# Cross-attention and experts on one core: all queries ahead of the attention, and a last batch filled with the output projection

## The chip, the cores and the metric

The kernel runs on 1 core of a Trainium2 chip. The metric is the device time of one execution in microseconds; the kernel before took 1449.58 us (median of 3 runs, 1445.87 to 1450.39). The engines that matter are TensorE (PE, matrix products and transposes), VectorE (DVE), ScalarE (ACT), GpSimd (POOL) and the DMA queues, most of them issued by SyncE (SP). Each engine works through its own instructions in the order in which they are written, and waits for others through semaphores.

## The reference

Sixteen batches of 112 tokens (1792 rows of width 512) attend to 375 context rows each, with 16 query heads in 4 groups over 4 key/value heads of width 128, then go through a router, a shared expert and 8 routed experts. Cut to what matters here:

```python
b, s, _ = hidden_states.shape          # 16, 112, 512 ; encoder 16, 375, 512
q = (layernorm(x) @ Wq + bq)           # 512 -> 16 heads x 128
k = (encoder @ Wk + bk); v = (encoder @ Wv + bv)     # 512 -> 4 heads x 128
q = rmsnorm(q, qn_w); k = rmsnorm(k, kn_w)           # over each head's 128
scores = einsum('bhsd,bhed->bhse', q, k) / sqrt(128) + mask
probs = softmax(scores, axis=-1)
out = einsum('bhse,bhed->bhsd', probs, v)
x = x + out @ Wo
...
x = x + (shared expert + the expert that the router chose)(layernorm(x))
```

## The kernel before

Every matrix operand is float32 held as a high part and a low part, so that a product is three matmuls (hi·hi, lo·hi, hi·lo; `products`, L281). ACT makes the high part by a cast, DVE the low part by a subtraction, and both read the same source, mostly a PSUM bank.

The work is in three phases. Attention is a loop of slots: a slot is one batch and one group of four heads (64 slots), and `run` (L287) unrolls it from b = -1, so that the slots of a batch also compute the keys, values and queries of what comes next. In a slot, PE (`slot`, L1323) projects the next slot's queries into qv_ps (12 products of 512 columns, 112 rows each), computes four scores (376 columns), four more groups of products for K or V of the next batch into k_ps, P times V of the slot before, and transposes the query and P. DVE takes the maximum of each score bank with the mask (L1169, a custom operation written as ISA in the lists of instructions), negates the four maxima together, adds the biases, scales, and makes the low parts; ACT squares queries and keys for the rms norm, takes the exponentials and makes the high parts; POOL computes the inverse roots (L1014 for queries, L1017 for keys) and scales the keys (L1019). K, V and Q each work out of one PSUM bank (k_ps serves both K and V). The output of a slot goes to DRAM (`attended`, 224 KB per slot).

The last batch has no further batch to project, so its slots have no K and V work; Wo (four pieces of 128 x 2048) is loaded then and split over the old Wq buffers (`wo_high`, L316; `wo_low`, L322).

The second phase projects `attended` with Wo in 14 tiles of 128 rows (48 products of 512 columns a tile, `project`, L810), adds the residual, normalises, turns the rows and computes router logits; the shared expert's weights are split in three of its tiles (SPLIT_AT = 1, 12, 13). The third phase is the routing, the shared expert and the routed experts (20 blocks of 128 rows). It is not changed.

The order of the work is written out by hand in the `slot` functions, one for each engine; nothing plans it.

## Time and profile before

| what | us |
| --- | --- |
| median of 3 runs (range) | 1449.58 (1445.87 to 1450.39) |
| the profiled execution, its own time | 1446.84 |
| its span | 1445.1 |
| PE busy | 1368.8 (95%) |
| DVE busy | 1000.4 (69%) |
| ACT busy | 819.9 (57%) |
| POOL busy | 283.8 (20%) |
| HBM read and written | 89.16 MB and 36.99 MB |

The chain of work that ended last is PE for 89% of the span. Five stretches are told apart below by what PE does: up to the first score (57.8 us), the fifteen batches that also project the next one (to 843.0), the last batch (to 903.6), the output projection (to 1076.5), and routing and experts. In the rows that give the time by stage, each line is `start:end span, busy of PE (x instructions) PEld DVE ACT POOL, granted clock of TensorE, DMA share, GB/s`; the clock is a share of 2.4 GHz. In the rows in order of time a line is `start us, duration, engine line op out<-in shapes xcount [idle before <-releaser]`. Ends of matmuls overlap the next one's start, so that the distance from start to start is the price and not the duration.

### The profile page before, as it was taken

The page shows a single profiled execution, that of the slowest core. Times are in us where ns is not written, and L with a number is a line of the kernel's source. Part 1 is how long each engine was busy: PE and PEld are TensorE (multiplying, and loading weights), DVE is VectorE, ACT ScalarE, POOL GpSimd, SP SyncE. Part 2 cuts the span into 40 slices and gives each one's busy share as a digit, 9 for nine tenths or more (in the row PEclk, how much of TensorE's full clock was granted, in tenths as well). Part 3 has the DMA queues.
Part 4 walks back from the last instruction along what each step waited for, and adds up shares of the span by engine and source line. Part 5 has one row for each costly group of instructions (what it writes and reads, how often), then busy time and mean ns, then how long its engine had stood idle before and what let it go on. Part 6 is the DMA issues. An engine that isn't in the chain of part 4 may idle for free.

```text
span 1445.1 us, 21643 instructions
## 1 busy us (share of the span) xinstructions
PE 1368.8 (95%) x6927; PEld 1139.8 (79%) x6927; DVE 1000.4 (69%) x2496; ACT 819.9 (57%) x2312; POOL 283.8 (20%) x286
## 2 busy tenths in 40 slices
PE   4899999999999999999999986999999998999995
PEld 3688888888888888888888865888887886777773
DVE  4677787777787777778777766443345333999994
ACT  4465676666666666567666655222222112889994
POOL 2122222122212222122221201000000111233432
PEclk9999999999999999999999997999999999999998
DMA  7107101101111110110110032644426226774331
GB/s 247 42 23 195 49 27 34 48 27 41 43 28 38 48 48 15 47 48 27 35 48 27 20 124 71 211 150 123 123 78 224 89 89 211 247 228 125 78 77 29
DMA packets 116938, 125.71 MB, mean 87 GB/s; under 512 B 41463, under 2 KB 81003, under 8 KB 116202
## 3 DMA queue, kind: packets, MB, share of 16 engines
q1 hardware_dynamic: 103514, 96.94, 21.8%
q0 software_dynamic: 5824, 12.97, 3.8%
q10 hardware_dynamic: 7488, 14.43, 3.0%
q8 instruction: 56, 0.92, 0.3%
q14 instruction: 56, 0.46, 0.1%
HBM read 89.16 MB, written 36.99 MB: 87 GB/s over the span
## 4 chain that ended last, share of the span: by engine, by line
PE 89%; DVE 3%; DMA 3%; ACT 2%; issue 1%; SPq 0%; POOL 0%; ACTq 0%; POOLq 0%; DVEq 0%
PE score_ps L283 12%; PE score_ps L285 11%; PE score_ps L284 11%; PE pT_ps L1270 6%; PE k_ps L283 6%; PE k_ps L284 6%; PE k_ps L285 6%; PE o_ps L283 4%; PE o_ps L285 4%; PE o_ps L284 4%; PE qv_ps L283 4%; PE qv_ps L285 4%; PE qv_ps L284 4%; PE turn_ps L1368 2%; PE turn_ps L1349 1%
## 5 line engine op out<-in xcount | busy, mean ns | idle before, releaser
L1075 ACT ACTIVATE probs<-probs,small 112x375 f32<-112x375 f32 x256 | 152.7, 598 | 78.5 <-DVE small L1173 78.5
L1169 DVE CUSTOM_DVE_ANT_0 probs<-score_ps,mask_sb 112x375 f32<-112x375 f32 x256 | 134.3, 546 | 73.7 <-PE score_ps L285 73.7
L1014 POOL TENSOR_TENSOR small<-small,minus_half 112x4 f32<-112x4 f32 x64 | 76.0, 1188 | 541.1 <-DVE small L1183 541.1
L377 DVE TENSOR_TENSOR chunk_lo<-expert_sb,chunk_hi 128x512 fp32r<-128x512 f32 x252 | 159.7, 688 | 14.2 <-ACT chunk_hi L372 13.4
L372 ACT CAST chunk_hi<-expert_sb 128x512 fp32r x252 | 146.2, 620 | 26.5 <-PE o_ps L285 10.6
L1107 ACT CAST pT_hi<-pT_ps 125x448 fp32r<-125x448 f32 x192 | 96.6, 538 | 98.5 <-PE pT_ps L1270 98.3
L1238 DVE TENSOR_TENSOR pT_lo<-pT_ps,pT_hi 125x448 fp32r<-125x448 f32 x192 | 113.4, 618 | 14.5 <-ACT pT_hi L1107 14.5
L1270 PE MATMUL pT_ps<-ident,probs 112*125 112x112 f32 x768 | 110.4, 281 | 5.7 <-DVE probs L1198 3.7
L1270 PEld LDWEIGHTS pT_ps<-ident,probs 112*125 112x125 f32 x768 | 101.2, 193 | 18.4 <-DVE probs L1198 9.3
L283 PE MATMUL qv_ps<-wq_hi,xT_hi 128*112 128x512 f32 x256 | 107.2, 419 | 0.0
L284 PE MATMUL qv_ps<-wq_lo,xT_hi 128*112 128x512 f32 x256 | 101.9, 398 | 0.0
L285 PE MATMUL qv_ps<-wq_hi,xT_lo 128*112 128x512 f32 x256 | 101.8, 398 | 0.0
L1198 DVE TENSOR_SCALAR probs<-probs,small 112x375 f32<-112x375 f32 x256 | 94.8, 413 | 4.5
L283 PE MATMUL score_ps<-kT_hi,qT_hi 128*112 128x376 f32 x256 | 94.7, 370 | 2.2 <-DVE small L1169 2.1
L283 PE MATMUL score_ps<-wq_hi,at_hi 128*128 128x512 f32 x224 | 90.8, 405 | 2.6 <-DVE wq_lo L325 2.6
L283 PE MATMUL k_ps<-wk_hi,ctx_hi 128*125 128x512 f32 x192 | 79.5, 414 | 14.1 <-DVE wk_lo L1138 12.6
L285 PE MATMUL score_ps<-wq_hi,at_lo 128*128 128x512 f32 x224 | 88.1, 393 | 0.0
L284 PE MATMUL score_ps<-wq_lo,at_hi 128*128 128x512 f32 x224 | 88.0, 393 | 0.0
L285 PE MATMUL score_ps<-kT_hi,qT_lo 128*112 128x376 f32 x256 | 86.0, 336 | 0.0
L284 PE MATMUL score_ps<-kT_lo,qT_hi 128*112 128x376 f32 x256 | 85.8, 335 | 0.0
L283 PE MATMUL k_ps<-wv_hi,ctx_hi 128*125 128x512 f32 x192 | 77.2, 402 | 5.4 <-DVE k_sb L1188 5.4
L1048 ACT ACTIVATE squares<-q_sb 112x128 bf16<-112x128 f32 x256 | 76.0, 300 | 8.8 <-DVE q_sb L1159 8.8
(203 smaller groups left out, 3552.6 us busy)
## 6 DMA issues: line engine op xcount, KB each, us to landing
attended<-o_sb SPq DMA_DIRECT2D x64, 224.0 KB, 2.4
at_raw<-attended SPq DMA_DIRECT2D x14, 1024.0 KB, 5.5
ctx_raw<-ctxT SPq DMA_DIRECT2D x16, 750.0 KB, 4.5
xs_rows<-zeros SPq DMA_DIRECT2D x4, 1344.0 KB, 12.5
expert_sb<-expert_gate SPq DMA_DIRECT2D x5, 1024.0 KB, 5.4
expert_sb<-expert_up SPq DMA_DIRECT2D x5, 1024.0 KB, 6.3
expert_sb<-expert_down SPq DMA_DIRECT2D x5, 1024.0 KB, 5.7
block_in<-xs_rows ACTq DMA_DIRECT2D x19, 256.5 KB, 2.8
```

The source lines that it names most:

```text
L283: nc.tensor.matmul(out, a[0], b[0], start=start, stop=False)
L284: nc.tensor.matmul(out, a[0], b[1], start=False, stop=False)
L285: return nc.tensor.matmul(out, a[1], b[0], start=False, stop=stop)
L372: nc.scalar.copy(chunk_part[k % RING][0][:], chunk_of(held, k)).then_inc(chunk_hi, 1)
L377: nc.vector.tensor_tensor(chunk_part[k % RING][1][:], chunk_of(held, k), chunk_part[k % RING][0][:].bitcast(F32), ALU.subtract).then_inc(c ...
L1014: nc.gpsimd.tensor_tensor(q_rs, q_ms, minus_half[0:S, :], ALU.pow).then_inc(q_rsqrt, 1)
L1075: nc.scalar.activation(probs[:, h, :], probs[:, h, :], ACT.Exp, bias=neg_top[:, h:h + 1], accum_out=total[:, h:h + 1]).then_inc(exped, 1)
L1107: nc.scalar.copy(pT_part[0][:, t, :], pT_ps[(3 * g + t) % 2][0:TK, 0:G * S]).then_inc(pT_hi, 1)
L1169: nc.vector.tensor_tensor_reduce(probs[:, h, :], score_ps[h % 2][0:S, 0:SE], mask_sb[:], 1.0, LOWEST, ALU.add, ALU.max, top[:, h:h + 1]).t ...
L1198: nc.vector.tensor_scalar(probs[:, h, :], probs[:, h, :], inv_total[:, h:h + 1], None, ALU.mult).then_inc(p_normed, 1)
L1238: nc.vector.tensor_tensor(pT_part[1][:, t, :], pT_ps[(3 * g + t) % 2][0:TK, 0:G * S], pT_part[0][:, t, :].bitcast(F32), ALU.subtract).then ...
L1270: last = nc.tensor.transpose(pT_ps[(3 * g + t) % 2][0:TK, h * S:(h + 1) * S], probs[:, h, t * TK:(t + 1) * TK], ident[0:S, 0:S])
```

## The change

The diff is in five parts.

1. **Queries first.** All 1792 rows are projected, normalised, scaled and turned before attention begins, in 14 tiles of 128 rows times 4 groups (56 units, two tiles taken together), and stored to a DRAM tensor `q_dram` in high and low parts (2 x 256 KB a unit). K and V of batch 0 stand at units 45 to 55. Each slot loads its own queries back (2 x 224 KB, ring of three buffers, asked for two slots ahead).
2. **A slot without queries.** PE's slot is now score 0 and 1, a filling, score 2 and 3, a filling, the key transposes, P times V of the slot before, a filling, the transposes of P in two halves of two heads. DVE alternates the low parts of P with the maxima and negates each maximum by itself, so that ACT can take each exponential singly. K and V have a bank each (k_ps, v_ps), and the third tile of P goes to turn_ps.
3. **Wo within attention.** The four pieces are loaded in slots 1 to 4 and split in 16 pieces of 512 columns in slots 5 to 20.
4. **The last batch's fillings are the output projection.** Tiles 0 and 1 go whole into k_ps and v_ps, and 10 heads of tile 2 into a score bank (38 heads of 3 products).
5. The shared expert's weights are split at tiles 4, 7 and 10 of the output projection.

Instructions of ACT in a slot with keys, in a middle batch. `q_sb` is the projected query, `k_sb` the projected key, `pT_ps` the transposed P. Before:

```order
L1107 CAST pT_hi<-pT_ps 125x448 [waits p_turned] x3
L1048 ACTIVATE squares,small<-q_sb 112x128 [waits k_squared,q_squared,q_biased]
L1048 ACTIVATE squares,small<-q_sb 112x128 x3
L1068 ACTIVATE kT_hi<-turn_ps,kw_sb 128x4x125 [waits k_turned]
L1075 ACTIVATE probs,small<-probs,small 112x375 [waits negated]
L1075 ACTIVATE probs,small<-probs,small 112x375 x3
L1048 ACTIVATE squares,small<-k_sb 125x128 [waits q_squared,k_squared,k_biased]
L1048 ACTIVATE squares,small<-k_sb 125x128 x3
L1093 CAST v_hi<-k_ps 125x512 [waits v_proj]
L1116 ACTIVATE o_sb<-o_ps,bv_sb 128x448 [waits o_stored,pv_done]
L1098 ACTIVATE qT_hi<-turn_ps,qws 128x448 [waits q_turned]
```

and after:

```order
L1243 CAST pT_hi<-pT_ps 125x448 [waits p_turned] x2
L1243 CAST pT_hi<-turn_ps 125x448 [waits p_turned]
L1212 ACTIVATE probs,small<-probs,small 112x375 [waits negated] x4
L1168 ACTIVATE kT_hi<-turn_ps,kw_sb 128x4x125 [waits k_turned]
L1157 ACTIVATE k_squares,small<-k_sb 125x128 [waits k_squared,k_mean,k_biased]
L1157 ACTIVATE k_squares,small<-k_sb 125x128 x3
L1248 ACTIVATE o_sb<-o_ps,bv_sb 128x448 [waits o_stored1,pv_done]
L1139 CAST ctx_hi<-ctx_raw 128x4x125 [waits v_proj,ctx_loaded]
```

The squares and the high part of the query are gone, and the exponentials wait for `negated` one by one. What is left comes in the same order, the high parts of P now standing in a row ahead of the exponentials.

Instructions of DVE from the low parts of P to the last negation. `ISA` rows are the maximum over a score bank (112x375) and its read-out. Before:

```order
L1238 TENSOR_TENSOR pT_lo<-pT_ps,pT_hi 125x448 [waits pT_hi] x2
L1159 TENSOR_TENSOR q_sb<-qv_ps,bq_sb 112x512 [waits q_proj]
L1238 TENSOR_TENSOR pT_lo<-pT_ps,pT_hi 125x448 [waits pT_hi]
L1169 ISA probs,small<-score_ps,mask_sb 112x375 [waits scored]
L1169 ISA small 112x1
L1169 ISA probs,small<-score_ps,mask_sb 112x375 [waits scored]
L1169 ISA small 112x1
L1169 ISA probs,small<-score_ps,mask_sb 112x375 [waits scored]
L1169 ISA small 112x1
L1169 ISA probs,small<-score_ps,mask_sb 112x375 [waits scored]
L1169 ISA small 112x1
L1173 TENSOR_SCALAR small<-small 112x4 [waits masked]
```

and after:

```order
L1458 TENSOR_TENSOR pT_lo<-pT_ps,pT_hi 125x448 [waits pT_hi]
L1395 ISA probs,small<-score_ps,mask_sb 112x375 [waits scored]
L1395 ISA small 112x1
L1458 TENSOR_TENSOR pT_lo<-pT_ps,pT_hi 125x448 [waits pT_hi]
L1395 ISA probs,small<-score_ps,mask_sb 112x375 [waits scored]
L1395 ISA small 112x1
L1400 TENSOR_SCALAR small<-small 112x1 [waits masked]
L1458 TENSOR_TENSOR pT_lo<-turn_ps,pT_hi 125x448 [waits pT_hi]
L1395 ISA probs,small<-score_ps,mask_sb 112x375 [waits scored]
L1395 ISA small 112x1
L1400 TENSOR_SCALAR small<-small 112x1 [waits masked]
L1395 ISA probs,small<-score_ps,mask_sb 112x375 [waits scored]
```

Before, two low parts of P, the bias of the next query, a third low part and then four maxima follow each other; now low parts and maxima alternate, and every maximum is negated by itself.

Instructions of PE in the fourth slot of a batch. Before, from the fourth score to the first product of P times V (the bank k_ps holds the third tile of V, whose first half stands ahead of these rows; four query products follow):

```order
L283 MATMUL score_ps<-kT_hi,qT_hi 112x376 [waits masked]
L284 MATMUL score_ps<-kT_lo,qT_hi 112x376
L285 MATMUL score_ps<-kT_hi,qT_lo 112x376
L283 MATMUL k_ps<-wv_hi,ctx_hi 125x512
L284 MATMUL k_ps<-wv_lo,ctx_hi 125x512
L285 MATMUL k_ps<-wv_hi,ctx_lo 125x512
L283 MATMUL k_ps<-wv_hi,ctx_hi 125x512
L284 MATMUL k_ps<-wv_lo,ctx_hi 125x512
L285 MATMUL k_ps<-wv_hi,ctx_lo 125x512
L283 MATMUL o_ps<-pT_hi,v_hi 128x448 [waits o_made,v_lo,pT_lo]
```

After, from the fourth score to the first product of P times V:

```order
L289 MATMUL score_ps<-kT_hi,qT_hi 112x376 [waits masked]
L290 MATMUL score_ps<-kT_lo,qT_hi 112x376
L291 MATMUL score_ps<-kT_hi,qT_lo 112x376
L289 MATMUL v_ps<-wv_hi,ctx_hi 125x512 [waits v_lo]
L290 MATMUL v_ps<-wv_lo,ctx_hi 125x512
L291 MATMUL v_ps<-wv_hi,ctx_lo 125x512
L289 MATMUL v_ps<-wv_hi,ctx_hi 125x512
L290 MATMUL v_ps<-wv_lo,ctx_hi 125x512
L291 MATMUL v_ps<-wv_hi,ctx_lo 125x512
L1535 MATMUL turn_ps<-ident,k_sb 128x125 [waits pT_lo,kT_lo,k_normed]
L1535 MATMUL turn_ps<-ident,k_sb 128x125 x3
L289 MATMUL o_ps<-pT_hi,v_hi 128x448 [waits pT_lo,v_lo,o_made]
```

Before, the slot held one tile of V and its second half follows without a wait. After, two tiles of V share v_ps within the slot: the second one's last products stand behind score 1, the third tile begins behind score 3 and waits for `v_lo`, the low part that DVE makes of the second tile out of the same bank.

The diff, cut to its core:

```diff
+Q_RING = 3
+UNITS = NKV * NT
+KV_AT, CTX_AT = 12, 20
+K_UNITS, V_UNITS = (46, 48, 50), (51, 53, 55)
+WO_AT = 5
-SPLIT_AT = (1, NT - 2, NT - 1)
+SPLIT_AT = (4, 7, 10)
...
+def tile_of(u):
+    return 2 * (u // 8) + u % 2
+def group_of(u):
+    return u % 8 // 2
...
         @block.sync
...
+                if 1 <= s <= 4:
+                    sp.wait_ge(q_proj, UNITS)
+                    sp.dma_start(wide_raw[:, s - 1, :].rearrange("p (h n) -> p h n", h=4),
+                                 wo.rearrange("(h p) n -> p h n", p=128)[:, 4 * s - 4:4 * s, :]).then_inc(wide_loaded[s - 1], 16)
...
         @block.scalar
+            def slot(b, g, s):
+                ahead = b < B - 1
+                if s > 0:
+                    for t in range(KT):
+                        high_p(s - 1, t)
+                for h in range(G):
+                    act.wait_ge(negated, 4 * s + h + 1)
+                    nc.scalar.activation(probs[:, h, :], probs[:, h, :], ACT.Exp, bias=neg_top[:, h:h + 1],
+                                         accum_out=total[:, h:h + 1]).then_inc(exped, 1)
+                    if h == 0 and g == 3 and ahead:
+                        v_high(b + 1, 1)
+                if g == 0 and 0 < b:
+                    v_high(b, 2)
+                if g > 0 and ahead:
+                    kT_high(b + 1, g - 1)
+                if g < KT and ahead:
+                    k_square(b + 1, g)
+                if s > 0:
+                    out_of(s - 1)
+                if g == 1 and ahead:
+                    v_high(b + 1, 0)
...
+                if WO_AT <= s < WO_AT + NH:
+                    h = s - WO_AT
...
         @block.vector
+            def slot(b, g, s):
+                for h in range(G):
+                    if h < KT and s > 0:
+                        low_p(s - 1, h)
+                    highest(s, h)
+                    if h > 0:
+                        negate(s, h - 1)
+                    if h == 2 and g == 3 and ahead:
+                        v_low(b + 1, 1)
+                negate(s, G - 1)
+                weigh(s, 0)
+                if g == 0 and 0 < b:
+                    v_low(b, 2)
+                if g > 0 and ahead:
+                    kT_low(b + 1, g - 1)
+                if g < KT and ahead:
+                    k_bias(b + 1, g)
+                weigh(s, 1)
...
         @block.tensor
+            for u in range(UNITS):
+                project_q(u)
+                if u >= 2:
+                    turn_q(u - 2)
...
+            def turn_p(b, g, s):
+                for heads in (range(G // 2), range(G // 2, G)):
+                    pe.wait_ge(p_normed, 4 * s + heads.stop)
+                    for t in range(KT):
...
+            def fill(b, g, part):
+                if b < B - 1:
+                    if part < 2 and g < KT:
+                        project_k(b + 1, g, range(2 * part, 2 * part + 2))
+                    elif g < 2:
+                        if part == 2:
+                            project_v(b + 1, 0, range(2 * g, 2 * g + 2))
+                    elif g == 2:
+                        project_v(b + 1, 1, range(2))
+                    else:
+                        project_v(b + 1, (1, 2, 2)[part], (range(2, 4), range(2), range(2, 4))[part])
+                else:
+                    heads = ((0, 2), (2, 5), (5, 8))[part]
+                    project(pe, g // 2, (k_ps, v_ps)[g // 2], range(8 * (g % 2) + heads[0], 8 * (g % 2) + heads[1]))
+                    if part == 2 and g == 3:
+                        pe.wait_ge(masked, 4 * 4 * B)
+                        project(pe, 2, score_ps[0], range(6))
+
+            def slot(b, g, s):
+                score(b, g, s, (0, 1))
+                fill(b, g, 0)
+                score(b, g, s, (2, 3))
+                fill(b, g, 1)
+                if g > 0 and b < B - 1:
+                    turn_k(b + 1, g - 1, s)
+                if s > 0:
+                    pv(s - 1)
+                fill(b, g, 2)
+                turn_p(b, g, s)
```

## Rows read from the trace of the kernel before

**Rows 1.** The page's slices of PE, 40 slices of 36.1 us.

```profile
PE   4899999999999999999999986999999998999995
```

**Rows 2.** Time by stage, engine by engine.

```profile
0.00:57.80 57.80, 32.97 (x116) 23.56 (x116) 28.73 (x37) 25.56 (x53) 10.75 (x20) 0.88 0.51 167
57.80:843.00 785.20, 784.36 (x4257) 673.41 (x4257) 608.87 (x1799) 509.90 (x1771) 169.81 (x165) 1.00 0.15 43
843.00:903.60 60.60, 41.19 (x171) 33.32 (x171) 40.13 (x98) 32.61 (x78) 7.45 (x10) 0.80 0.37 115
903.60:1076.50 172.90, 172.09 (x823) 143.25 (x824) 67.99 (x94) 39.49 (x31) 7.29 (x14) 0.99 0.44 137
1076.50:1445.00 368.50, 338.21 (x1562) 266.30 (x1560) 254.67 (x470) 212.30 (x381) 88.46 (x78) 0.97 0.46 139
```

**Rows 3.** PE in order of time, one slot: start, us, line, out<-in.

```profile
402.50 0.33 PE L285 MATMUL score_ps<-kT_hi,qT_lo 128*112 128x376 f32 x1
402.67 0.59 PE L1349 MATMUL turn_ps<-ident,k_sb 125*128 125x125 f32 x4
403.02 0.41 PE L283 MATMUL score_ps<-kT_hi,qT_hi 128*112 128x376 f32 x1
...
404.78 0.39 PE L285 MATMUL k_ps<-wk_hi,ctx_lo 128*125 128x512 f32 x1
405.01 0.37 PE L283 MATMUL o_ps<-pT_hi,v_hi 125*128 125x448 f32 x1
405.21 0.36 PE L284 MATMUL o_ps<-pT_lo,v_hi 125*128 125x448 f32 x1
...
408.72 1.13 PE L1270 MATMUL pT_ps<-ident,probs 112*125 112x112 f32 x8
409.61 0.47 PE L283 MATMUL qv_ps<-wq_hi,xT_hi 128*112 128x512 f32 x1
```

**Rows 4.** PE in order of time, at the start.

```profile
21.09 0.76 PE L283 MATMUL k_ps<-wv_hi,ctx_hi 128*125 128x512 f32 x1 [3.46 <-DVE k_sb L1188]
21.65 0.63 PE L284 MATMUL k_ps<-wv_lo,ctx_hi 128*125 128x512 f32 x1
22.07 0.63 PE L285 MATMUL k_ps<-wv_hi,ctx_lo 128*125 128x512 f32 x1
```

**Rows 5.** Groups by line: count | busy us, mean ns | idle before, releaser.

```profile
L1075 ACT ACTIVATE probs<-probs,small 112x375 f32<-112x375 f32 x256 | 152.7, 598 | 78.5 <-DVE small L1173 78.5
...
L1169 DVE CUSTOM_DVE_ANT_0 probs<-score_ps,mask_sb 112x375 f32<-112x375 f32 x256 | 134.3, 546 | 73.7 <-PE score_ps L285 73.7
L1238 DVE TENSOR_TENSOR pT_lo<-pT_ps,pT_hi 125x448 fp32r<-125x448 f32 x192 | 113.4, 618 | 14.5 <-ACT pT_hi L1107 14.5
...
L1048 ACT ACTIVATE squares<-k_sb 125x128 bf16<-125x128 f32 x192 | 56.4, 295 | 12.3 <-DVE k_sb L1188 12.3
...
L1116 ACT ACTIVATE o_sb<-o_ps,bv_sb 128x448 f32<-128x448 f32 x64 | 40.0, 625 | 0.0
...
L1178 DVE SCALAR_TENSOR_TENSOR kT_lo<-turn_ps,kw_sb,kT_hi 128x500 fp32r<-128x500 f32 x48 | 35.2, 733 | 4.0 <-ACT kT_hi L1068 4.0
...
L1188 DVE TENSOR_TENSOR k_sb<-k_ps,bk_sb 125x512 f32<-125x512 f32 x48 | 33.0, 687 | 7.4 <-PE k_ps L285 7.3
L1068 ACT ACTIVATE kT_hi<-turn_ps,kw_sb 128x500 fp32r<-128x500 f32 x48 | 32.8, 683 | 74.7 <-PE turn_ps L1349 74.7
...
L1093 ACT CAST v_hi<-k_ps 125x512 fp32r<-125x512 f32 x48 | 27.9, 580 | 38.3 <-PE k_ps L285 38.2
...
L320 ACT CAST wq_hi<-wo_stage 128x2048 fp32r<-128x2048 f32 x4 | 7.6, 1895 | 2.8 <-DMA wo_stage<-wo 2.8
```

**Rows 6.** POOL in order of time, last batch.

```profile
859.89 1.01 POOL L1014 TENSOR_TENSOR small<-small,minus_half 112x4 f32<-112x4 f32 x1 [12.86 <-DVE small L1183]
875.23 3.00 POOL L1014 TENSOR_TENSOR small<-small,minus_half 112x4 f32<-112x4 f32 x1 [14.33 <-DVE small L1183]
```

**Rows 7.** DVE in order of time, beside the second of these.

```profile
875.06 2.29 DVE L325 TENSOR_TENSOR wq_lo<-wo_stage,wq_hi 128x2048 fp32r<-128x2048 f32 x1
```

1122 lines of the change are left out of this document (629 added, 493 removed).

## The prediction

> **What bounds the kernel now.** I read the page's slices first, then the time by stage, then the instructions in order of time, and last the groups by line for the prices. In the slices PE stands at 9 from the second to the twenty-third and shows two holes: the start, and slices 24 and 25 behind the middle [rows 1]. By stage [rows 2]: 57.8 us pass before the first score, with PE idle for 24.8 of them and the mean clock at 0.88; fifteen batches of attention (57.8 to 843.0) hold PE busy for 784.4 of 785.2 us; the sixteenth takes 60.6 us with PE busy 41.2 at a mean clock of 0.80; the output projection runs 172.9 us for 14 tiles, 12.35 each; routing, shared and routed experts take the last 368.5. That leaves 0.8 us of waits for PE in fifteen batches. A batch there takes 785.2 / 15 = 52.3 us, a slot (one batch, one group of heads) 13.1. DVE is busy 78% and ACT 65% of it, so both have room as long as the slot is that long. What the change is worth therefore hangs on whether a slot without the query projection is still bound by PE.
>
> What stands on PE, DVE and ACT in these stretches, before and after, is in the excerpts of the change.
>
> **PE's prices.** Start to start in a full pipe [rows 3]: a product of 512 columns 0.23 us (404.78 to 405.01), of 448 columns 0.20, of 376 columns 0.17, four transposes 0.35 (402.67 to 403.02), eight transposes of P 0.89. The page's busy times of single matmuls (0.39) overlap and can't be summed.
>
> **Stage A, start to first score: 57.8 becomes about 250.** A unit is one 128-row tile and one group: 12 products of 512 columns and four transposes, 12 x 0.232 + 0.44 = 3.22 us. 56 units are 180 us; 14 turns of x 6; keys and values of batch 0 are 72 products, 16.7, plus 1: 204 us of PE. Rows are fuller: 672 products instead of 768, which saves 96 x 0.232 = 22 us of PE, and some 4 in transposes. What comes on top:
> - The start. Two layer norms stand on DVE ahead of the first weight split; I count (an estimate, from splits of 0.69 and a norm of about 1.6 with root and scaling 0.7 and 0.5) load 3.5, two norms 4.8, two splits 1.4: 9.7 us.
> - Units 2, 4 and 6 each wait for a 2048-wide group of Wq. Its high part on ACT stands behind the squares of the unit before, its low part on DVE behind that: 0.7 bias, 1.4 squares, 1.9 high, 2.3 low are 6.3 us after a projection's end [rows 5, 7], and one further projection (2.8) covers part: three waits of 3.2 to 3.8. Before, a wait of 3.46 was followed by products that take 0.63 us instead of 0.39 and come 0.43 apart, the 1.2 GHz level [rows 3, 4]; a unit's 12 products at 0.43 are 2.4 us more, and I add that to each. The first eight units end near 54.
> - 40 units in the middle. DVE's own ring there is mean square, POOL root 1.01 [rows 6], four scales 0.8, low part 0.67, mean square again: 2.8 us, under PE's 3.2. Two of eight units have a layer-norm measurement (1.15, plus POOL's other root 0.6 ahead) and run at 4.5, so eight units take about 28.3 instead of 26.7: 141.
> - Eleven units carry a 512-wide piece of Wk, Wv or the context. Its two-SBUF-input low part can meet POOL's root: 0.1 to 0.9 each, taken as 0.8: 9.
> - The last eight, 25.8 plus keys and values 16.7; then 4 us until the last query has gone through root, scale, turn and split.
> Sum 54 + 141 + 9 + 42 + 4 = 250, bounds 236 (full clock behind the three waits, -7, and no slow units in the middle, -7) and 264 (the eleven late units at twice the surcharge, +9, and one more wait with its half clock, +6).
> Stores are 512 KB per unit. A load of 1 MB in equal 512-byte runs before fits easily beside, as the DMA share of 0.44 in the output projection shows with such loads on top of others [rows 2]; they cost nothing. ACT's high part of unit u waits for the store of u-2, two units or 6.4 us back, which hides it.
>
> **Stage B, fifteen batches: 785.2 becomes about 639.** PE per slot: 12 x 0.17 + 18 x 0.232 + 0.35 + 9 x 0.204 + 1.25 = 9.65 us, 9.3 without the key transposes: 38.4 per batch, 576 in all. That would be the answer if PE stayed the bound. But the cover of 13 us goes, and what is late next is a ring through ACT and DVE. In a slot with keys (the second and third of a batch) it runs: three low parts of P alternating with three maxima and a negation on DVE, 3 x 0.59 + 3 x 0.52 + 0.17 = 3.51; the last three exponentials 1.79; key high part 0.68; key low part 0.73; key bias 0.69; four squares 1.17; output bias 0.62; high part of V 0.58 (or of the context); its low part, priced as the key bias (same shape, out of PSUM), 0.69; and only behind that does DVE take up the next slot's P [rows 5] (busy time over count, which leaves overlap out). The sum is 10.5, and I take 10.4. The first slot has V's two splits in place of the keys' and then the context's: 10.3. PE's own 9.65 is shorter, and its slack (score 4 needs maximum 2; the second half of P's transposes needs the last scaling) is about 0.4 us each, so it waits from there on.
> The fourth slot has no ring but a bank: the third tile of V is projected in the second filling, into the bank that the second tile left after the first filling, and waits for its low part. That stands behind P's low part, two maxima, a negation, one exponential and V's high part: 2.3 + 0.6 + 0.6 + 0.7; then PE still has 1.39 + 0.35 + 1.84 + 1.39 and most of P's transposes: 10.9. A batch is 10.3 + 10.4 + 10.4 + 10.9 = 42.0, 15 are 630. PE waits 1.3 us in the fourth slot and 0.7 to 1.0 in each of the others.
> Wo's 16 pieces ride in slots 5 to 20, twelve of them in slots of the ring: 0.6 each, up to 1.6 where DVE's low part meets POOL's root or key scaling; taken as 0.85: +10. The first slot has no P of a slot before: -1. Sum 639; bounds 576 and 672 (a ring longer by 0.7 in every slot).
> Each slot's queries come back in 2 x 224 KB, asked for two slots (20 us) ahead behind a ring of three, on SP ahead of the store that it waits for: hidden, and 0 unless landing takes over 10 us.
>
> **Stage C, the last batch: 60.6 becomes about 48.5.** PE per slot is 2.05 + 1.84 + 1.25 and eight heads of the output projection, 24 x 0.23 = 5.5: 10.7, and six more heads in the last. The first slot waits for tile 0's low part (loaded in the slot before, 5.5 us, high 1.9, low 2.3): +1.5. Chain work without keys stays below 10. 4 x 10.7 + 4.2 + 1.5 = 48.5, bounds 47 and 60. So 38 heads (26.4 us of PE) go where PE stood idle for 19.4 us at a mean clock of 0.80 [rows 2].
>
> **Stage D: 172.9 becomes about 147.** 186 heads are left, 11 whole tiles at 12.35 = 135.8, and 10 heads, 7.0, two turns and routes 2.3 and the last P times V 1.8. **Stage E** stays, 367.5: the last split of the shared weights no longer stands in the last tile, which gives 1 at most.
>
> **Sum.** 250 + 639 + 48.5 + 147 + 367.5 = 1452 us of span against 1445.1; the profiled execution was 1446.8 with 1.7 around the span, so 1453.7, and the median of the runs shown is 2.7 above it: 1456. By stage that is +192, -146, -12, -26 and -1: PE saves 26 us of work and fills the last batch, and gives it back as 63 us of waits and Wo's splits above its own work in attention (639 - 576 = 63, with Wo's 10 in it) and as 46 in stage A (250 - 204).
>
> **Rivals.**
> - PE stays the bound in attention (the other side). If the ring is under 9.7 us, through more overlap than the group means show or because ACT's work moves ahead in waits, B is near 15 x 39.5 = 592 with Wo at 5: 1456 - 43 = 1413, and at the very best 1392. For it: DVE is busy for 10.1 us of a slot before (608.87 / 60) and ACT for 8.5, and some 2.6 of each belong to the queries and go. Against: these are shares of in-order queues that hand over to each other nine times per slot. It decides at a ring of 9.65.
> - DVE and POOL block each other. With a 2.29 us two-input split beside it on DVE, POOL's root took 3.00 instead of 1.01 [rows 6, 7]. In the new slot the root and key scaling (2.1 us) start just ahead of the context's and Wo's low parts. If each slot with keys pays 0.7, B grows by 32: 1488. By the Trainium skill (SBUF — State Buffer, "SBUF: two separate sides") the pair of ports that the two share is an exclusive lock held for the whole instruction; the trace agrees with its 3.00. By that rule the low part would wait, or make the key scaling wait, in most of these slots.
> - PE's waits pull the clock down. The idle 19.4 us of the last batch before came with a clock of 0.80 [rows 2], and a wait of 3.46 with the 1.2 GHz level [rows 4]. If the fourth slot's 1.3 us do that in each batch, 12 products at the lower level cost 2.4 us each time: +36, 1492. Against it: in the last 368.5 us PE idles 30 in many short waits, and the mean clock is 0.97 all the same [rows 2].
> - It doesn't do what it says: the filled heads wait for the attended tiles, C is 60 and not 48.5: 1468.
>
> **Chances.** The ring governs as worked out: 0.46, with its own range 1438 to 1476. PE-bound: 0.31. Port blocking: 0.13. Clock: 0.05. Late filling: 0.05. A measurement of this kernel tells about 0.3% from no change, 4.3 us. Faster (below 1445): 0.31 and a sliver of the first case, 0.33; within: 0.17; slower: 0.50. The range goes down to 1402, as half of the PE-bound case lies above 1413 and little below 1402, and up to 1486, short of the two slowest cases.
>
> **What would show it.** First score near 250 us; in attention a batch of 42 us with PE busy about 91%, its waits named after P's low part, V's low part and the maxima, and the longest in every fourth slot; the period in slots 5 to 20 longer by half a microsecond or more; the last batch under 50 us; clock 1.00 from the middle of stage A on. A batch of 39 us or less makes the forecast wrong and the first rival right. POOL roots of 1.5 us and more in attention would speak for the second.

## The result: slower by 1.3%, where 0.4% was forecast

The kernel with the change takes 1465.55 us (median of 4 runs, 1465.28 to 1468.29); the kernel before took 1448.57 in 4 runs. The ratio is 1.0127 (95% interval 1.0108 to 1.0147). The forecast was 1456; the direction is right, the size is not: 17 us instead of the 6 us against the median that the prediction started from.

The time by stage, of the changed kernel, with the columns as before: range, span, busy of PE, PEld, DVE, ACT and POOL, granted clock, DMA share, GB/s. The stages are the queries up to the first score, fifteen batches, the last batch up to its last transposes of P, the rest of the output projection, routing and experts.

```profile
0.00:247.40 247.40, 215.49 (x1036) 172.53 (x1036) 178.68 (x495) 135.48 (x569) 74.81 (x86) 0.99 0.58 174
247.40:884.30 636.90, 603.31 (x3232) 515.97 (x3232) 475.94 (x1495) 402.19 (x1225) 99.88 (x99) 0.99 0.36 100
884.30:937.20 52.90, 49.72 (x249) 42.54 (x248) 33.91 (x97) 23.66 (x53) 1.12 (x2) 0.97 0.37 105
937.20:1093.40 156.20, 149.88 (x719) 124.57 (x719) 63.09 (x87) 37.52 (x33) 7.25 (x11) 0.98 0.42 133
1093.40:1463.90 370.50, 339.83 (x1562) 267.39 (x1560) 253.02 (x469) 212.26 (x381) 86.20 (x78) 0.97 0.46 139
```

Against [rows 2] the reader sees where the time went. Forecast and measured side by side:

| stage | before | forecast | measured |
| --- | --- | --- | --- |
| A, to the first score | 57.8 | 250 | 247.4 |
| B, fifteen batches | 785.2 | 639 | 636.9 |
| C, last batch | 60.6 | 48.5 | 52.9 |
| D, rest of the projection | 172.9 | 147 | 156.2 |
| E, routing and experts | 368.5 | 367.5 | 370.5 |
| span | 1445.1 | 1452 | 1463.9 |

Stage A costs 189.6 more and stage B gives 148.3 back; C and D give 24.4 back where 38 were forecast; E is 2.0 longer. A and B together came within 5 us, but for B that is luck: it is the sum of errors of opposite sign, as the experiments show. The page's slices of PE and its clock, of the changed kernel:

```profile
PE   5889999999989999999999999989999998999995
...
PEclk9999999999999999999999999999999998999998
```

The start reads 5, 8, 8 where it read 4, 8, 9 in [rows 1], and the hole of slices 24 and 25 is gone; PE's busy share is nevertheless 93% instead of 95%, as many small waits are spread over slices that mostly still read 9.

**A batch outside Wo's stretch** (PE in order of time; the first score of each of four slots, the fourth slot's fourth score and its third tile of V, and the next batch's first score):

```profile
637.56 0.41 PE L289 MATMUL score_ps<-kT_hi,qT_hi 128*112 128x376 f32 x1
...
647.44 0.41 PE L289 MATMUL score_ps<-kT_hi,qT_hi 128*112 128x376 f32 x1
...
657.27 0.41 PE L289 MATMUL score_ps<-kT_hi,qT_hi 128*112 128x376 f32 x1
...
667.26 0.41 PE L289 MATMUL score_ps<-kT_hi,qT_hi 128*112 128x376 f32 x1
...
670.40 0.42 PE L289 MATMUL score_ps<-kT_hi,qT_hi 128*112 128x376 f32 x1
...
672.40 0.49 PE L289 MATMUL v_ps<-wv_hi,ctx_hi 128*125 128x512 f32 x1 [1.22 <-DVE v_lo L1344]
...
678.76 0.40 PE L289 MATMUL score_ps<-kT_hi,qT_hi 128*112 128x376 f32 x1
```

The slots take 9.88, 9.83, 9.99 and 11.50 us: 41.2 in all, against a forecast of 10.3, 10.4, 10.4 and 10.9. The wait is 1.22 us before `v_ps<-wv_hi,ctx_hi`, in the fourth slot. PE's waits from 468 to 884 us, by what they waited for (total, times, longest):

```profile
PE v_ps L289 <- DVE v_lo L1344: 14.3, 20, 1.2
PE score_ps L289 <- DVE small L1395: 0.9, 2, 0.7
```

20 waits for V's low part are nearly all there is: one of 1.2 us in each fourth slot, one of 0.2 in each first. The two waits for a maximum belong to the last of Wo's pieces (batch 5); no low part of P appears. So PE and not the ring of the prediction sets the first two slots, and the third but for 0.2 us.

**Wo's stretch.** The pieces are split from 308.9 to 481.9 us; PE's waits in the batches from 247 to 468 us:

```profile
PE score_ps L289 <- DVE small L1395: 11.2, 22, 1.0
PE v_ps L289 <- DVE v_lo L1344: 7.0, 9, 1.2
```

Here PE waits for maxima. One piece, on DVE in order of time, and what POOL does beside it, and then PE:

```profile
447.40 0.69 DVE L1344 TENSOR_TENSOR v_lo<-v_ps,v_hi 125x512 fp32r<-125x512 f32 x1 [0.82 <-ACT v_hi L1173]
448.01 1.33 DVE L1443 TENSOR_TENSOR wq_lo<-wide_raw,wq_hi 128x512 fp32r<-128x512 f32 x1
449.26 0.61 DVE L1458 TENSOR_TENSOR pT_lo<-pT_ps,pT_hi 125x448 fp32r<-125x448 f32 x1
```

```profile
446.66 1.01 POOL L1087 TENSOR_TENSOR small<-small,minus_half 125x4 f32<-125x4 f32 x1 [9.13 <-DVE small L1333]
447.75 1.04 POOL L1089 TENSOR_TENSOR k_sb<-k_sb,small 125x512 f32<-125x512 f32 x1
```

```profile
450.39 0.42 PE L289 MATMUL score_ps<-kT_hi,qT_hi 128*112 128x376 f32 x1 [0.71 <-DVE small L1395]
```

Wo's split takes 1.33 us instead of the 0.69 that the split of V just ahead of it takes at the same size, since POOL scales keys (447.75, 1.04 us) when it begins. The low part of P starts behind it at 449.26, the maximum after that, and PE's third score waits 0.71 us.

**The ring, and splits that don't pay.** DVE in the second slot of the batch shown above, up to the low part of P that opens the third, and POOL beside it:

```profile
647.62 0.68 DVE L1297 TENSOR_TENSOR ctx_lo<-ctx_raw,ctx_hi 128x500 fp32r<-128x500 f32 x1 [0.85 <-ACT ctx_hi L1139]
648.22 0.62 DVE L1458 TENSOR_TENSOR pT_lo<-pT_ps,pT_hi 125x448 fp32r<-125x448 f32 x1
...
653.96 0.74 DVE L1338 SCALAR_TENSOR_TENSOR kT_lo<-turn_ps,kw_sb,kT_hi 128x500 fp32r<-128x500 f32 x1 [0.81 <-ACT kT_hi L1168]
654.62 0.68 DVE L1328 TENSOR_TENSOR k_sb<-k_ps,bk_sb 125x512 f32<-125x512 f32 x1
...
657.64 0.69 DVE L1344 TENSOR_TENSOR v_lo<-v_ps,v_hi 125x512 fp32r<-125x512 f32 x1 [0.82 <-ACT v_hi L1173]
658.25 0.61 DVE L1458 TENSOR_TENSOR pT_lo<-pT_ps,pT_hi 125x448 fp32r<-125x448 f32 x1
```

```profile
647.94 1.26 POOL L1089 TENSOR_TENSOR k_sb<-k_sb,small 125x512 f32<-125x512 f32 x1
...
657.99 1.04 POOL L1089 TENSOR_TENSOR k_sb<-k_sb,small 125x512 f32<-125x512 f32 x1
```

The ring exists, in the order of the prediction: from the first low part of P (648.22) over the key's low part, the bias and V's low part to the next slot's low part of P (658.25) it takes 10.03 us, and the next turn 10.02. PE's second slot takes 9.83 all the same and its third 9.99: DVE stands 0.78 us behind PE's first score in the second slot (648.22 to 647.44), 0.98 in the third and 1.01 in the fourth, so the slack takes up the difference in the second slot and is used up in the third.

The split of the context (647.62) reads both its inputs from SBUF, begins 0.32 us ahead of the scaling and keeps 0.68; then it is POOL's scaling that takes 1.26 instead of 1.04. The low part of P reads one input from a PSUM bank, begins within the scaling and takes 0.61 all the same.

**The output projection.** PE in order of time, from the second tile's rows to the third's:

```profile
947.32 1.12 PE L824 MATMUL turn_ps<-ident,h_out 128*128 128x128 f32 x4 [1.25 <-DVE h_out L362]
...
963.02 0.66 PE L824 MATMUL turn_ps<-ident,h_out 128*128 128x128 f32 x4 [3.82 <-DVE h_out L362]
...
964.37 0.63 PE L289 MATMUL score_ps<-wq_hi,at_hi 128*128 128x512 f32 x1
...
965.65 0.63 PE L289 MATMUL score_ps<-wq_hi,at_hi 128*128 128x512 f32 x1
```

Two waits for normalised rows (`turn_ps<-ident,h_out`), of 1.25 and 3.82 us. Behind each, products take 0.63 us and come 0.43 apart, the 1.2 GHz level (964.37 to 965.65 is three of them). The waits are 5.1 us and the lower clock behind them adds some 3 (an estimate, from eleven or twelve products at 0.43 instead of 0.23 and a slower turn): most of the 9.2 by which stage D is longer than forecast.

### The profile page after: what moved, and what is told of

It is laid out like the page before. It is cut to its first block and busy times, and to the rows that moved or that the text cites. A ratio compares the mean times of both kernels' runs of the same rounds, so it can differ in the third digit from the quotient of the medians.

```text
span 1463.9 us, 21971 instructions
## 1 busy us (share of the span) xinstructions
PE 1358.2 (93%) x6791; PEld 1123.0 (77%) x6791; DVE 1004.6 (69%) x2643; ACT 811.1 (55%) x2259; POOL 269.3 (18%) x276
## 5 line engine op out<-in xcount | busy, mean ns | idle before, releaser
L404 ACT CAST chunk_hi<-expert_sb 128x512 fp32r x252 | 146.4, 620 | 29.6 <-PE o_ps L291 10.7
L1087 POOL TENSOR_TENSOR small<-small,minus_half 125x4 f32<-125x4 f32 x48 | 48.6, 1012 | 520.7 <-DVE small L1333 520.7
L289 PE MATMUL v_ps<-wv_hi,ctx_hi 128*125 128x512 f32 x192 | 80.0, 416 | 21.3 <-DVE v_lo L1344 21.3
L1157 ACT ACTIVATE k_squares<-k_sb 125x128 bf16<-125x128 f32 x192 | 57.0, 298 | 73.0 <-DVE k_sb L1328 73.0
L1458 DVE TENSOR_TENSOR pT_lo<-pT_ps,pT_hi 125x448 fp32r<-125x448 f32 x128 | 79.0, 618 | 19.5 <-ACT pT_hi L1243 19.5
L1082 POOL TENSOR_TENSOR small<-small,minus_half 128x4 f32<-128x4 f32 x56 | 58.4, 1043 | 125.6 <-DVE small L1317 125.3
L1147 ACT ACTIVATE q_squares<-q_sb 128x128 bf16<-128x128 f32 x224 | 66.1, 297 | 27.6 <-DVE q_sb L1305 27.5
L291 PE MATMUL v_ps<-wv_hi,ctx_lo 128*125 128x512 f32 x192 | 76.8, 400 | 0.0
L290 PE MATMUL v_ps<-wv_lo,ctx_hi 128*125 128x512 f32 x192 | 76.7, 400 | 0.0
L290 PE MATMUL k_ps<-wk_lo,ctx_hi 128*125 128x512 f32 x192 | 76.0, 396 | 0.0
L291 PE MATMUL k_ps<-wk_hi,ctx_lo 128*125 128x512 f32 x192 | 76.0, 396 | 0.0
```

What stands on the lines that cost most here:

```text
L289: nc.tensor.matmul(out, a[0], b[0], start=start, stop=False)
L290: nc.tensor.matmul(out, a[0], b[1], start=False, stop=False)
L291: return nc.tensor.matmul(out, a[1], b[0], start=False, stop=stop)
L404: nc.scalar.copy(chunk_part[k % RING][0][:], chunk_of(held, k)).then_inc(chunk_hi, 1)
L1082: nc.gpsimd.tensor_tensor(q_rs, q_ms, minus_half[:], ALU.pow).then_inc(q_rsqrt, 1)
L1147: last = nc.scalar.activation(q_squares[:, at], q_sb[u % 3][:, at], ACT.Square, accum_out=q_ss[:, h:h + 1])
```

## The experiments

All times are medians; the kernel before ran beside each at 1446.6 to 1448.4. Except where said, the edit is made to the changed kernel alone. The last three columns are lengths in the profiled execution: stage A; stage B, from the first slot's first score to that of the last batch's; and stages C and D up to the end of the router's last products (243.0 before, by the same two points).

| kernel | us | ratio to before (95%) | A | B | C and D to the router |
| --- | --- | --- | --- | --- | --- |
| changed | 1465.6 | 1.0127 (1.0108 to 1.0147) | 247.4 | 636.8 | 217.2 |
| V bank | 1448.1 | 1.0012 (1.0001 to 1.0022) | 250.9 | 618.8 | 214.6 |
| fewer squares | 1439.2 | 0.9948 (0.9931 to 0.9964) | 250.9 | 613.3 | 215.6 |
| key bias first | 1444.2 | 0.9979 (0.9968 to 0.9991) | 248.8 | 613.9 | 215.7 |
| Wo's high part moved | 1466.1 | 1.0143 (1.0125 to 1.0161) | 246.2 | 637.1 | 215.3 |
| Wo's both parts moved | 1446.9 | 0.9997 (0.9985 to 1.0009) | 250.2 | 615.9 | 218.9 |
| order of rows | 1457.9 | 1.0070 (1.0043 to 1.0097) | 251.6 | 636.7 | 206.7 |
| no filling | 1472.1 | 1.0173 (1.0152 to 1.0194) | 247.2 | 636.5 | 219.5 |
| order of the start | 1457.9 | 1.0078 (1.0054 to 1.0101) | 241.1 | 637.0 | 217.6 |
| all orders together | 1399.3 | 0.9673 (0.9653 to 0.9693) | 239.5 | 589.4 | 206.4 |
| all, without the filling | 1412.1 | 0.9754 (0.9738 to 0.9771) | 239.0 | 589.3 | 217.6 |

Stage A comes out anywhere from 246 to 252 us with unchanged orders, and the first slot of the last batch anywhere from 12.2 to 14.6 (14.6 in the changed kernel), so a difference of a few us is read from the stage that the edit touches, not from the total alone, and 2.4 us of a difference in the last column can be that slot.

**1. What bounds a slot: fewer squares.** From batch 2 on the kernel leaves out three of the four squares of each key tile, so that its key norm and its output are not the reference's.

```diff
-                for h in range(NKV):
+                for h in (range(NKV) if b < 2 else range(1)):
                     last = nc.scalar.activation(k_squares[0:TK, at], k_sb[:, at], ACT.Square, ...)
```

> The changed kernel with three of the four squares of the keys left out from batch 2 on (the key norm is then not the reference's). They stand on ACT inside the prediction's ring and take 0.9 us in three slots of a batch, 39 slots in all. Theory 1 (PE is the bound there): slots stay at 9.8 to 10.0, the time at 1465 less at most 4. Theory 2 (the ring sets the slot): 0.6 to 0.9 us less per slot, 1430 to 1442.

Measured: 1439.2. By the total that is theory 2 (1430 to 1442) and not theory 1 (1461 or more). But the profile puts the gain in two places. In the nine batches behind Wo's stretch the first three slots are 9.88, 9.82 and 9.82 instead of 9.88, 9.82 and 10.00 and the fourth 11.0 instead of 11.5, so a batch is 40.5 for 41.2: 0.7 where the ring asked for 2.7. The slots that stood at 9.8 didn't move. The other 17 us are in Wo's slots, which fall from 11.25 to 9.8 or 10.7. PE's waits from 468 us on:

```profile
PE v_ps L289 <- DVE v_lo L1344: 11.6, 19, 1.0
```

Twelve of Wo's sixteen pieces were slow in the changed kernel (1.33 to 1.53 us) and four are here (1.52), since POOL gets and finishes the keys earlier. So outside Wo's stretch theory 1 holds, but for 0.2 us in the third slot, where the ring of 10.0 us falls below PE's own time, and 0.5 in the fourth; within it a chain through ACT, POOL and DVE does count, which neither theory had sized. That the total fell where theory 2 had put it is a coincidence.

**2. The fourth slot's wait: another bank.** The edit, cut; two more waits of PE keep the uses of the bank apart.

```diff
+        v_bank = (v_ps, k_ps, v_ps)
-                    wait(pe, v_lo, n)
+                    if t == 1:
+                        pe.wait_ge(k_biased, KT * b + KT)
+                    else:
+                        wait(pe, v_lo, n - t // 2)
```

> The changed kernel (1465.5 us) with the second tile of V projected into the key bank, which is free in the fourth slot, so that the third tile doesn't wait for the second one's low part. Theory 1 (outside Wo's slots PE's own 9.8 us per slot is the bound, and only named waits come on top): the fourth slot goes from 11.5 to about 10.0 us, the first from 9.88 to 9.8, 15 batches give 24 us: 1441, batch 39.6. Theory 2 (the prediction's ring through ACT and DVE sets the slot): the fourth slot becomes a ring slot of 10.4 or more and the others don't move: 1449 or more.

Measured: 1448.1, a batch 40.3. The fourth slot falls to 9.81, PE's own time (theory 2 had it at 10.4 or more), but the third one grows from 10.0 to 10.84. PE's waits from 468 us on:

```profile
PE k_ps L290 <- DVE k_sb L1330: 5.6, 10, 0.6
PE v_ps L290 <- DVE v_lo L1346: 2.3, 10, 0.2
```

The wait moved: the second tile of V now waits 0.6 us in each third slot for DVE to take the key out of its bank. Outside Wo's stretch 0.9 of the expected 1.6 us a batch came; stage B as a whole is 18.0 shorter, with 10 of them in the five batches of Wo's stretch. What stayed is a turn of two instructions on DVE, as experiment 8 shows: with the key bias first the third slot is 9.8 beside this bank too.

**3. That turn alone: the key bias first.**

```diff
+                if g < KT and ahead:
+                    k_bias(b + 1, g)
                 if g > 0 and ahead:
                     kT_low(b + 1, g - 1)
-                if g < KT and ahead:
-                    k_bias(b + 1, g)
```

> The changed kernel with one order altered: on DVE the key bias ahead of the key's low part, in a gap of 0.81 us where DVE waits for ACT. It shortens the chain low part, bias, squares through ACT and DVE by 0.7 in three slots of a batch. Theory 1 (PE's own work bounds these slots outside Wo's stretch): there 9.8 us stay, the third falls from 10.0 to 9.8, the fourth may gain a few tenths, 4 to 8 us; in Wo's slots the key scaling on POOL ends earlier and the split is freed in part, 5 to 10 more: 1448 to 1457. Theory 2 (the ring of the prediction everywhere): 0.7 in 45 slots, 31 us, and Wo's besides: 1434 or less.

Measured: 1444.2, below the range of theory 1 (1448 to 1457) and well above theory 2, and faster than the kernel before by 0.2% (0.1 to 0.3). Outside Wo's stretch a batch is 40.5 (9.88, 9.82, 9.81, 11.02), as theory 1 has it, and no slot falls below 9.8. In Wo's stretch 13 us came where 5 to 10 were expected. DVE in order of time, the splits of four pieces in one batch:

```profile
402.50 0.68 DVE L1443 TENSOR_TENSOR wq_lo<-wide_raw,wq_hi 128x512 fp32r<-128x512 f32 x1
...
413.34 0.68 DVE L1443 TENSOR_TENSOR wq_lo<-wide_raw,wq_hi 128x512 fp32r<-128x512 f32 x1
...
424.64 1.53 DVE L1443 TENSOR_TENSOR wq_lo<-wide_raw,wq_hi 128x512 fp32r<-128x512 f32 x1
...
435.30 0.92 DVE L1443 TENSOR_TENSOR wq_lo<-wide_raw,wq_hi 128x512 fp32r<-128x512 f32 x1
```

Which of the two engines pays is a matter of who starts first. The piece at 402.50 begins 0.03 us ahead of POOL's scaling (402.53) and keeps 0.68, while the scaling takes 1.55 instead of 1.04. The piece at 424.64 begins behind the scaling (424.36, 1.26 long) and takes 1.53; the one at 435.30 meets only its end (434.64, 1.04 long) and takes 0.92. The slot behind the piece of 1.53 is the one that stays at 11.25; the others are 9.9, 10.05 and 11.0.

**4. What Wo costs: its place.** First only the high part is moved on ACT, ahead of the exponentials (the same lines at the slot's end go; cut here and in the next edit):

```diff
                     for t in range(KT):
                         high_p(s - 1, t)
+                if WO_AT <= s < WO_AT + NH:
+                    nc.scalar.copy(wide_part[0][...], wide_raw[...]).then_inc(wo_hi, 1)
                 for h in range(G):
```

> The changed kernel with only Wo's high part moved, ahead of the exponentials; the low part stays at the slot's end beside POOL. Theory A (the low part beside POOL is what costs): no change, 1462 to 1468. Theory C (the chain high part, then low part, costs): 0.5 us less per slot, 1457 or less.

Measured: 1466.1, no change, and stage B 637.1: it is not the chain of high and low part. Then DVE's low part as well, ahead of V's or the key's low part, where DVE waits 0.8 us for ACT:

```diff
                 weigh(s, 0)
+                if WO_AT <= s < WO_AT + NH:
+                    nc.vector.tensor_tensor(wide_part[1][...], wide_raw[...], ..., ALU.subtract).then_inc(wo_lo, 1)
```

> The changed kernel with Wo's high part moved on ACT ahead of the exponentials and its low part on DVE ahead of the key's low part, where both engines wait; away from POOL's key scaling. Slots 5 to 20 cost 19.7 us more than others now. Theory A (queue place: the low part beside POOL's scaling takes 1.33 to 1.53 instead of 0.69 and delays the maxima): the low part takes 0.69 in a gap of 0.8, 15 to 20 us go: 1446 to 1450. Theory B (ACT and DVE are short of time in these slots, wherever it stands): 0.7 us a slot stays, 1456 or more.

Measured: 1446.9, 18.7 us less, and stage B 615.9. The group of these splits (count, busy us, mean ns) in the changed kernel, then in this one:

```profile
L1443 DVE TENSOR_TENSOR wq_lo<-wide_raw,wq_hi 128x512 fp32r<-128x512 f32 x16 | 20.3, 1268 | 0.0
```

```profile
L1428 DVE TENSOR_TENSOR wq_lo<-wide_raw,wq_hi 128x512 fp32r<-128x512 f32 x16 | 10.9, 684 | 0.0
```

Every piece takes 0.68 us, and batches in Wo's stretch take 41.23 like the others: the work is the same, its price is zero. That confirms theory A. The two moves of this edit, away from POOL and into a gap, can be told apart in the changed kernel: four of its pieces stood at the end of fourth slots, where POOL scales nothing, took 0.68, and the slots behind them stayed at 9.9. So it is the meeting with POOL that costs, and not the place at the slot's end. The Trainium skill (SBUF — State Buffer, "SBUF: two separate sides") calls the port pair that DVE and POOL share an exclusive lock, which whichever of a DVE instruction with two SBUF inputs and a POOL instruction starts first holds for its whole length. The traces agree for splits and key scaling: DVE's takes up to 1.53 us when the scaling began first and 0.68 otherwise, and the scaling takes 1.26 to 1.55 instead of 1.04 when such a split began first. They don't show it for POOL's root: the context's split at 647.62 begins within it (646.85, 1.01 long) and keeps 0.68.

**5. The two waits for rows.**

```diff
-                    for n in range(3):
-                        sp.dma_start(shared_raw[n]...).then_inc(shared_loaded[n], 16)
                     store_h(0)
+                if i in (3, 4, 5):
+                    sp.dma_start(shared_raw[i - 3]...).then_inc(shared_loaded[i - 3], 16)
...
-                at_low(dve, 3)
                 normal_rows(dve, 1)
+                at_low(dve, 3)
```

> The changed kernel with two orders altered in the output projection: the store of the first tile's rows is issued ahead of the three 1 MB loads of the shared expert's weights (which come one tile later each), and the rows of the second tile are normalised before the split of the fourth attended tile. Theory (the 9 us by which the projection missed the forecast are two waits of PE for the normalised rows, 1.25 and 3.82 us, each with products at half the clock behind it): 8 us less, 1456 to 1459. Rival (the load of 3 MB and the splits are late in any order): the waits come back under another name and the time stays above 1462.

Measured: 1457.9, 7.6 less. In the profiled executions C and D are 10.5 us shorter (206.7 for 217.2), of which 2.0 are the first slot of the last batch (12.6 for 14.6), which the edit doesn't touch: 8.5 are its own. The two waits stand in all six other kernels that have the filling and the old order of rows (4.6 to 7.1 us together), and in none with the new order. The waits for `h_out` are gone; what is left of PE's waits in the projection:

```profile
PE turn_ps L848 <- ACT hT_f L555: 0.8, 1, 0.8
PE k_ps L833 <- ACT hT_f L555: 0.5, 1, 0.5
```

The first of them was the longer split of the fourth tile ahead of the rows on DVE. The second can be read in the changed kernel's queue of SP, its store of the rows of tile 0, its landing time and the instruction on DVE that needed the buffer back:

```profile
947.46 1.51 SPq L426 DMA_DIRECT2D gate_raw<-shared_gate  x1
949.02 1.11 SPq L426 DMA_DIRECT2D up_raw<-shared_up  x1
950.17 0.71 SPq L426 DMA_DIRECT2D down_raw<-shared_down  x1
950.93 2.80 SPq L415 DMA_DIRECT2D h_rows<-h_out  x2
```

```profile
h_rows<-h_out SPq DMA_DIRECT2D x2, 256.0 KB, 11.3
```

```profile
962.42 0.55 DVE L362 TENSOR_SCALAR h_out<-x,small 128x512 f32<-128x512 f32 x1 [8.66 <-issue]
```

The store of the first tile's rows is issued at 950.93 behind three loads of 1 MB, and the stores of rows in this stretch land 11.3 us after issue (the median of two): 962.2. DVE's `h_out` for the third tile waits in the kernel for that store (`h_stored`), as the two row buffers take turns, and starts at 962.42 after 8.66 us in which the profile names no other engine ("issue"). In the kernel before the queue stood the other way round; the loads were issued 12 us ahead of the first store (the first load and the first store):

```profile
906.73 0.43 SPq L388 DMA_DIRECT2D gate_raw<-shared_gate  x1
...
919.99 0.34 SPq L403 DMA_DIRECT2D h_rows<-h_out  x1
```

(The two edits went in together; which gave what is read from the two waits, not measured apart.)

**6. What the filling is worth.** The edit on PE, cut; what the other engines do for the filling (loading, splitting and normalising the first tiles) moves behind the last slot with it.

```diff
     in fill(b, g, part):
-                else:
-                    project(pe, g // 2, (k_ps, v_ps)[g // 2], ...)
     in tail:
                 pv(4 * B - 1)
+                project(pe, 0, k_ps, range(NH))
+                project(pe, 1, v_ps, range(NH))
+                project(pe, 2, score_ps[0], range(TURN_AFTER))
```

> The changed kernel with the filling of the last batch undone: the 38 heads (26.4 us of PE) that stood in its four slots follow behind the last P times V. Theory 1 (the filling takes the place of idle PE): the last batch falls from 52.9 us to about 37 (a chain through ACT and DVE of 9 us a slot, at half clock for a part), the projection grows by 26, 1475 to 1478 in all. Theory 2 (without key work the four slots run at PE's own 5 us): the last batch takes 25 and nothing is lost, 1465.

Measured: 1472.1, 6.5 us more, between the two. The last batch up to its last P times V, without the filling:

```profile
883.70:923.80 40.10, 29.01 (x144) 24.04 (x144) 29.50 (x90) 23.36 (x54) 0.00 (x0) 0.91 0.38 106
```

It takes 40.1 us with PE busy for 29.0; with the filling it took 57.7 with 42 heads in it, four of them behind the last slot (42 x 3 x 0.23 = 29.0 us). So 17.6 us are added for 29.0 of work: the filling saves 11.4, but the two waits for rows (8.5 us by experiment 5) exist only with it, and 2.3 are left by these two profiles (219.5 for 217.2). That is on the low side, as the first slot took 14.6 with the filling and 12.2 without: the four kernels with the filling and the same order of rows whose first slot is 12.2 take 214.6 to 215.7 for C and D, and against them the filling is worth 4 to 5. With the waits gone:

> The kernel with all alterations (1399.3 us), and the filling of the last batch undone as before: the 38 heads follow the last P times V. The filling alone was worth 2 us by the profiles of the changed kernel (C and D 219.5 without it, 217.2 with it), where 9 us were lost to the two waits for rows. Theory (the filling's own worth is hidden by these waits): without them it costs 9 to 13 us to undo it: 1408 to 1412. Rival (the filled slots are longer by what they take in): 1403 or less.

Measured: 1412.1 against 1399.3, 12.8 us, just above the theory's range, and 11.2 in C and D by the profiles (217.6 for 206.4). So the filling is worth about twice as much once the waits are gone, 12.8 us instead of 6.5: part of its worth was hidden.

**7. The start.**

```diff
+                if u in (0, 2, 4):
+                    wq_high(u // 2 + 1)
                 if u < UNITS:
                     q_square(u)
-                if u in (0, 2, 4):
-                    wq_high(u // 2 + 1)
...
+                if u < UNITS:
+                    q_meansq(u)
                 if u % 8 in (2, 4) and u < UNITS - 8:
                     ln_measure(2 * (u // 8 + 1) + u % 8 // 4)
```

with the same turns on DVE (Wq's low part ahead of the bias) and on POOL (the query's root ahead of the layer norm's).

> The changed kernel with two orders altered in the stage of the queries: each 2048-wide group of Wq is split ahead of the squares and the bias of its unit, and the layer norm's statistics stand behind the mean square of the query. Theory (three waits of 3.6, 2.9 and 2.9 us for Wq's low part with half clock behind each, and 2 us more in each of ten units with statistics): the first eight units take 8 us less, the forty after them 8 less, 1448 to 1453. Rival (DVE is as full as PE there, so that the delay moves to the next unit): 1460 or more.

Measured: 1457.9. It is 7.7 less, not 12 to 17. In the first 60 us, PE's waits in the changed kernel and in this one:

```profile
PE o_ps L289 <- DVE wq_lo L1285: 9.4, 3, 3.6
```

```profile
PE score_ps L1498 <- DVE q_sb L1311: 7.4, 3, 3.5
```

The waits for Wq's low part (9.4 us) are gone, and in their place PE waits 7.4 us for the scaled queries, which now stand behind the splits: the first eight units end at 50.1 instead of 51.6. That is the rival's mechanism, and its price of 1460 or more was too high. The next 37 units take 129.1 instead of 134.5: there the theory holds, for 5.4 of its 8 us.

**8. All together.** V bank, Wo's both parts, key bias first, order of rows, order of the start.

> All alterations together: second tile of V in the key bank, Wo's splits where ACT and DVE wait, the key bias ahead of the key's low part on DVE (so that the third slot's new wait of 0.6 us for it goes), the orders of the output projection and those of the start. If the causes add up: 1465 - 19 (Wo) - 24 (V bank with the key bias early, a batch of 39.5) - 8 (rows) - 14 (start) = 1400. If a ring through ACT and DVE takes over once the bank no longer limits: a batch stays at 40.3 or more and the time at 1412 or more.

Measured: 1399.3 (1398.4 to 1403.2), 3.3% below the kernel before (0.9653 to 0.9693). A batch is 39.3 us (9.88, 9.81, 9.81, 9.81), in Wo's stretch as well. Stage B:

```profile
239.50:828.90 589.40, 586.07 (x3230) 517.87 (x3231) 467.29 (x1495) 405.13 (x1226) 97.36 (x99) 1.00 0.39 108
```

PE is busy for 586.1 of 589.4 us; what is left is mostly a wait of 0.2 for V's low part in the first slot of each batch. No ring took over once the bank no longer limited: PE's own 9.8 us a slot is the floor of this arrangement. The total hit the 1400 of the expectation by terms that balance: stage B gave 47.4 where 43 were expected, C and D 10.8 for 8, and the start 7.9 for 14.

## Why the prediction was wrong, step by step

Two steps failed. The one that made the number wrong is stage D: the forecast put nothing there for PE's waits for normalised rows, one behind a store that queues after three loads and one behind a split, and it came out 9.2 us longer; a wait and slots priced too low in stage C add 4.4. The other is the ring through ACT and DVE in stage B: it was to govern the time, and it hardly bound; there another error hid it. The span came out 11.9 us above the forecast: +4.4 in C, +9.2 in D and +3.0 in E, less 2.6 in A and 2.1 in B.

- **Stage A: right as a sum.** 247.4 for 250. The first eight units ended at 51.6 (54 forecast); the three waits for Wq were 3.6, 2.9 and 2.9 (3.2 to 3.8 forecast), and half clock stood behind the first and the third only (mean clock 0.63 and 0.65 in about 4 us after them); the second was followed by products 0.23 apart, at 2.4 GHz.
- **Stage B, PE's own work: too low by a little.** 9.65 a slot was forecast from the prices of [rows 3]; 9.8 is measured in slots that don't wait. The difference stands behind transposes: the first product there costs 0.24 instead of 0.17 (647.44 to 647.68) and 0.29 instead of 0.20 (652.73 to 653.02). The first slot, priced at 9.3, keeps its wait of 0.2 for V's bank and takes 9.88. 38.4 a batch (the forecast's own four slots add up to 38.25) became 39.3.
- **Stage B, the ring: this step failed.** The forecast had it at 10.5 us and as the bound of the first three slots, 31.1 us; they take 29.7, where PE's own is 29.4. The order of the chain was right, its length was not: start to start it takes 10.03. Of the 0.4 us too much 0.25 lie in the low parts of P and the maxima (3.26 up to the second exponential, where 3.51 was priced) and the rest in the last 0.1 us of an instruction, in which the next one on the same engine already starts: the key's low part 0.66 instead of 0.73, the output bias 0.52 instead of 0.62, V's low part 0.61 instead of 0.69. And the forecast let PE wait for the ring in every one of these slots, where the slack of the second takes up its 0.2 us and the long fourth slot gives the slack back (in the batch's first slot DVE stands 0.40 behind, 637.56 to 637.96). With the key bias early or three squares less the ring is below PE's time, and the third slot falls to 9.8 (experiments 1 and 3). In the fourth slot the place and the cause (the V bank) were right but the price was 11.5 instead of 10.9. So a batch came to 41.2 for 42.0, 12 us less over the fifteen, and Wo, next, took 9.7 of them back: 636.9 for 639 is luck.
- **Stage B, Wo: mis-sized.** +10 was forecast, 19.7 measured (the batches of Wo's stretch against 41.2). The range of a piece was put at 0.6 to 1.6 and 0.85 was taken, near the low end; twelve of sixteen took 1.33 to 1.53 on DVE, and the slots behind them are 1.25 to 1.5 longer, since the maxima stand behind the split. In two of four such batches the waits of the fourth slot together (0.9, 0.2 and 1.2 us) also drew the clock down, 1.5 us each.
- **Stage C: short by 4.4.** The first slot took 14.6 instead of 12.2: the wait for the first attended tile was 2.0 (1.5 forecast), and products behind it ran at half clock for 3.5 us. In five other kernels with the filling the wait was 1.1 and the slot 12.2, at full clock, so that this part is not certain to come. The third slot took 11.5 and the fourth 16.1, where 10.7 and 14.9 were forecast; these 2 us come in all of them.
- **Stage D: the term that was missing.** 156.2 for 147. The forecast priced the tiles, and asked of no order who waits behind the three loads of the shared weights: the store of rows does, and through a buffer DVE, and then PE. Before, the loads were issued 12 us ahead of the first store; with the filling, the first tiles' rows are ready by the time the loads are issued, and the store is written behind them. The other wait, 1.25 us, is the split of the fourth tile, 2.29 us on DVE, ahead of the second tile's rows. With both orders turned, 8.5 of the 9.2 us went.
- **Stage E: 370.5 for 367.5.** In this execution 2.0 us longer than before rather than 1 shorter; from kernel to kernel it moves by about 5, and none of the edits touch it.

Of the rivals, the second (DVE and POOL block each other) was true, but for DVE in one place only, Wo's splits. The splits of the context took 0.68 as ever, as they begin ahead of the key scaling, which then pays 0.2 us on an idle engine; those of V, out of PSUM, took 0.69. Its sign, roots of 1.5 us on POOL, did not come: they took 1.01. The first (PE the bound) was true for the first two slots and nearly for the third outside Wo's stretch. The third, priced for a wait of 1.3 us in every fourth slot, was seen in two batches only: outside Wo's stretch the fourth slot's wait of 1.2 us was followed by products at the full clock each time.

## What to carry to other kernels

A sum of group means along a suspected ring comes out too long, as the next instruction of an engine starts ahead of the last one's end: here it gave 10.5 us for 10.0, and PE's own 9.8 lay so near that the half microsecond decided. Read such a chain start to start, and ask how much slack the engine that it feeds has in the slot before. Whether a split is hidden is a matter of its place: ask of each moved DVE instruction with both inputs in SBUF whether POOL works beside it and which of the two begins first, and which gap the engine has elsewhere (18.7 us for two moved steps). And when loads are moved or consumers come earlier, list every store that queues behind them on the same queue and who needs its buffer back.
